# A one-batch first and last feed-forward group, and gate-up products ahead of small operations, in a fused attention and expert feed-forward kernel

## The edit

The first and the last group take one batch each, so there are nine groups of 64 steps in place of eight; START falls from step 83 to step 51. All operations of a feed-forward step that have tokens as their free size are cut to the group's width (256 or 512). Apart from that, ScalarE's high copy of the hidden tile and VectorE's product with the up-projection move to an earlier place in the step.

```diff
-    GROUPS = B // GB
+    GROUPS = B // GB + 1
...
-    START = GB * STEPS + 19
+    START = (GB - 1) * STEPS + 19
...
+        def batch_at(g, k):
+            return GB * g + k - 1
+        def places(g):
+            return [k for k in range(GB) if 0 <= batch_at(g, k) < B]
+        def width(g):
+            return N * len(places(g))
+        def tokens_of(tok, g):
+            return tok[:, places(g)[0]:places(g)[-1] + 1].rearrange("p k n -> p (k n)")
...
-        EARLY_WEIGHTS = {(1, 4): (0, 0), (1, 12): (1, 0), (1, 20): (2, 0), (2, 1): (0, 1), (2, 9): (1, 1)}
+        EARLY_WEIGHTS = {(0, 4): (0, 0), (0, 12): (1, 0), (0, 20): (2, 0), (1, 1): (0, 1), (1, 9): (1, 1)}
...
-                        mm = pe.matmul(ps[:], wt[:, c, q * P:(q + 1) * P], tok[:, c].rearrange("p k n -> p (k n)"),
+                        mm = pe.matmul(ps[:, 0:width(g)], wt[:, c, q * P:(q + 1) * P], tokens_of(tok[:, c], g),
...
-                        mm = pe.matmul(ps_o[:, c, :], wt[:, q, c * P:(c + 1) * P], hid[:],
+                        mm = pe.matmul(ps_o[:, c, 0:w], wt[:, q, c * P:(c + 1) * P], hid[:, 0:w],
...
-                act.activation(hf[:], ps_g[:], ACT.Tanh, scale=0.5).then_inc(tanh_done, 1)
+                act.activation(hf[:, 0:w], ps_g[:, 0:w], ACT.Tanh, scale=0.5).then_inc(tanh_done, 1)
...
-                dve.tensor_tensor(hf[:], hf[:], ps_u[:], ALU.mult).then_inc(hf_done, 1)
+                dve.tensor_tensor(hf[:, 0:w], hf[:, 0:w], ps_u[:, 0:w], ALU.mult).then_inc(hf_done, 1)
...
                         weights_ahead(f)
+                        if f + 1 < FSTEPS:
+                            high_of(f + 1)
...
-                    if f is not None and f + 1 < FSTEPS:
-                        high_of(f + 1)
                     name, k, d, one, _ = misc(turn, step)
...
                         gate_of(f + 1)
+                        hidden_of(f + 1)
...
-                    if f is not None and f + 1 < FSTEPS:
-                        hidden_of(f + 1)
                     if f is not None and f % EXPERT == EXPERT - 1:
                         weigh_output(f, 0)
```

More of the change, by code:

```diff
@@ L266, in f, with batches_to @@
                 return f if 0 <= f < FSTEPS else None
+        def batch_at(g, k):
+            return GB * g + k - 1
+        def places(g):
+            return [k for k in range(GB) if 0 <= batch_at(g, k) < B]
+        def batches_to(g):
+            return min(max(batch_at(g, GB), 0), B)
+        def width(g):
+            return N * len(places(g))
+        def tokens_of(tok, g):
+            return tok[:, places(g)[0]:places(g)[-1] + 1].rearrange("p k n -> p (k n)")
         def wait_for(eng, counter, nth):
@@ L293, in released @@
             if name == "y":
-                return [] if turn.closed is None else [(y_done, turn.closed * GB + k + 1)]
+                return [] if turn.closed is None or k not in places(turn.closed) else [(y_done, batch_at(turn.closed, k) + 1)]
             if name == "qq":
@@ L385, in tokens @@
         def tokens(batch):
-            g, k = batch // GB, batch % GB
+            g, k = (batch + 1) // GB, (batch + 1) % GB
             return xh[g % 2][:, :, k, :], xl[g % 2][:, :, k, :]
@@ L447, in body @@
                         first_loads()
-                    if (turn.b, step) in ((1, 6), (1, 14), (1, 22)):
+                    if (turn.b, step) in ((0, 6), (0, 14), (0, 22)):
                         load_weights((step - 6) // 8, 1)
@@ L463, in body @@
                         combine_ahead(f)
[L464 to L470, removed]
+                    for k in places(turn.closed) if turn.closed is not None else ():
+                        if step == 10 + 2 * k:
+                            load_residual(turn.closed, k)
+                        if step == 24 + 2 * k:
+                            batch = batch_at(turn.closed, k)
+                            eng.wait_ge(y_done, batch + 1)
+                            eng.dma_start(out_v[:, bass.ds(batch * QT, QT), :],
+                                          yt[k][:].rearrange("p (t n) -> p t n", n=D)).then_inc(y_out[k], 16)
             def load_weights(n, unit):
@@ L504, in load_combine @@
                 if e == 0:
-                    eng.wait_ge(cw_out.sem, 16 * GB * (g + 1))
+                    eng.wait_ge(cw_out.sem, 16 * batches_to(g))
                 wait_for(eng, wout_done, DC * (expert - 1))
-                eng.dma_start(cwb[expert % 2][:], d_cw[bass.ds(e, 1), bass.ds(g * PN, PN)]
-                              .broadcast_to([P, PN])).then_inc(cwb_in[expert % 2], 16)
+                eng.dma_start(cwb[expert % 2][:, 0:width(g)], d_cw[bass.ds(e, 1), bass.ds(batches_to(g - 1) * N, width(g))]
+                              .broadcast_to([P, width(g)])).then_inc(cwb_in[expert % 2], 16)
             def load_residual(g, k):
-                batch = g * GB + k
+                batch = batch_at(g, k)
                 eng.wait_ge(x1_out.sem, 16 * (batch + 1))
-                wait_for(eng, y_out[k], 16 * g)
+                wait_for(eng, y_out[k], 16 * (batch // GB))
                 eng.dma_start(yt[k][:].rearrange("p (t n) -> p t n", n=D),
@@ L519, in _ @@
             for k in range(GB):
-                eng.wait_ge(y_out[k], 16 * GROUPS)
+                eng.wait_ge(y_out[k], 16 * (B // GB))
             for count in (x1_out, cw_out):
@@ L658, in gate @@
                     for count in (x2T_h, x2T_l):
-                        pe.wait_ge(count.sem, GB * (f // GROUP + 1))
+                        pe.wait_ge(count.sem, batches_to(f // GROUP))
                 wait_for(pe, gate_done, f)
@@ L671, in down @@
             def down(f):
-                unit, q, at = f // FC, f % FC, f % EXPERT
+                unit, q, at, w = f // FC, f % FC, f % EXPERT, width(f // GROUP)
                 pe.wait_ge(hl_done, f + 1)
@@ L763, in tanh_of @@
                 wait_for(act, hl_done, f)
-                act.activation(hf[:], ps_g[:], ACT.Tanh, scale=0.5).then_inc(tanh_done, 1)
+                w = width(f // GROUP)
+                act.activation(hf[:, 0:w], ps_g[:, 0:w], ACT.Tanh, scale=0.5).then_inc(tanh_done, 1)
             def high_of(f):
                 act.wait_ge(hf_done, f + 1)
-                act.activation(h_hi[f % FC][:], hf[:], ACT.Copy).then_inc(hh_done, 1)
+                w = width(f // GROUP)
+                act.activation(h_hi[f % FC][:, 0:w], hf[:, 0:w], ACT.Copy).then_inc(hh_done, 1)
             def weights_high(n, unit):
@@ L858, in body @@
                         if name == "x2T":
-                            wait_for(act, u_ps, GROUP * ((turn.b - 1) // GB - 1))
+                            wait_for(act, u_ps, GROUP * (turn.b // GB - 1))
                         if name == "aT" and turn.has(0):
@@ L918, in gate_of @@
                 dve.wait_ge(tanh_done, f + 1)
-                dve.scalar_tensor_tensor(out=hf[:], in0=hf[:], scalar=1.0, in1=ps_g[:],
+                w = width(f // GROUP)
+                dve.scalar_tensor_tensor(out=hf[:, 0:w], in0=hf[:, 0:w], scalar=1.0, in1=ps_g[:, 0:w],
                                          op0=ALU.add, op1=ALU.mult).then_inc(gate_done, 1)
@@ L925, in hidden_of @@
                 dve.wait_ge(u_ps, f + 1)
-                dve.tensor_tensor(hf[:], hf[:], ps_u[:], ALU.mult).then_inc(hf_done, 1)
+                w = width(f // GROUP)
+                dve.tensor_tensor(hf[:, 0:w], hf[:, 0:w], ps_u[:, 0:w], ALU.mult).then_inc(hf_done, 1)
             def low_of(f):
                 dve.wait_ge(hh_done, f + 1)
-                dve.tensor_tensor(h_lo[f % FC][:], hf[:], h_hi[f % FC][:].bitcast(F32), ALU.subtract).then_inc(hl_done, 1)
+                w = width(f // GROUP)
+                dve.tensor_tensor(h_lo[f % FC][:, 0:w], hf[:, 0:w], h_hi[f % FC][:, 0:w].bitcast(F32),
+                                  ALU.subtract).then_inc(hl_done, 1)
             def weigh_output(f, c):
@@ L936, in weigh_output @@
                 g, e = expert // E, expert % E
+                w = width(g)
                 dve.wait_ge(d_ps, DC * f + c + 1)
@@ L940, in weigh_output @@
                 if e == 0:
-                    wait_for(dve, y_ps, GB * g)
-                    part = acc[:, c].rearrange("p k n -> p (k n)")
+                    wait_for(dve, y_ps, batches_to(g - 1))
+                    part = tokens_of(acc[:, c], g)
                 else:
                     wait_for(dve, acc_done, ADDS * g + DC * (e - 2) + c + 1)
-                    part = wout[:, c, :]
-                dve.scalar_tensor_tensor(out=part, in0=ps_o[:, c, :], scalar=0.5, in1=cwb[expert % 2][:],
+                    part = wout[:, c, 0:w]
+                dve.scalar_tensor_tensor(out=part, in0=ps_o[:, c, 0:w], scalar=0.5, in1=cwb[expert % 2][:, 0:w],
                                          op0=ALU.mult, op1=ALU.mult).then_inc(wout_done, 1)
@@ L1073, in body @@
                     if name == "y":
-                        dve.wait_ge(y_ps, turn.closed * GB + k + 1)
```

(8 more changed lines are left out.)

## What the kernel has to compute

```python
x = x + attention(layernorm(x), fside, ctx)      # 16 heads of 16; 256 keys and 256 memory slots
h = layernorm(x)
router = softmax(h @ w_router); gate_w = softmax(h @ w_gating / 0.1)
g = einsum('bsh,ehf->ebsf', h, w_gate)           # 8 experts, 256 -> 1024
u = einsum('bsh,ehf->ebsf', h, w_up)
expert_out = einsum('ebsf,efh->ebsh', silu(g) * u, w_down)
cw = router * gate_w; cw = cw / (sum(cw) + 1e-9)
out = x + einsum('ebsh,bse->bsh', expert_out, cw)
```

## Baseline

| | before |
|---|---|
| runs, us | 2821.57, 2824.51, 2820.4 |
| profiled execution, us | 2821.44 |
| its span, us | 2819.1 |
| mean granted TensorE clock | 0.992 |
| TensorE busy | 2740.4 us, 97% |
| VectorE busy | 2202.1 us, 78% |
| ScalarE busy | 1679.3 us, 60% |
| GpSimd busy | 1719.8 us, 61% |
| DMA | 252.25 MB, mean 89 GB/s |
| TensorE idle before the first up matmul (line 647), ended by VectorE line 926 | 18.0 us over the span |

### Its profile

One profiled execution on the slowest core, in us unless ns is written; L12 is line 12 of the kernel. 1 busy time (PEld: TensorE's weight loads), 2 busy tenths in 40 slices (PEclk: granted clock), 3 DMA queues, 4 the chain that ended last, 5 costly groups with the idle time before them and its releaser, 6 DMA issues.

```text
span 2819.1 us, 47288 instructions
## 1 busy us (share of the span) xinstructions
PE 2740.4 (97%) x16416; PEld 2235.2 (79%) x16416; DVE 2202.1 (78%) x3255; ACT 1679.3 (60%) x3238; POOL 1719.8 (61%) x1631
## 2 busy tenths in 40 slices
PE   6889999999999999999999999999999999999998
PEld 4668878787887878878788787878878788778887
DVE  7977788878788787877787888787887878776665
ACT  6756566565665666565665665656656565544443
POOL 5756566666666566656665665665665656654554
PEclk9999999999999999999999999999999999999999
DMA  2113223232332322333232322323323232233332
GB/s 68 35 57 96 77 91 99 90 101 73 97 97 87 105 78 91 94 94 95 83 97 80 106 89 79 102 78 106 94 76 102 74 100 90 91 105 109 105 105 82
DMA packets 251273, 252.25 MB, mean 89 GB/s; under 512 B 15904, under 2 KB 242848, under 8 KB 251040
## 3 DMA queue, kind: packets, MB, share of 16 engines
q1 hardware_dynamic: 251040, 249.25, 28.5%
HBM read 240.66 MB, written 8.52 MB: 88 GB/s over the span
## 4 chain that ended last, share of the span: by engine, by line
PE 82%; DVE 9%; issue 5%; ACT 4%; DMA 0%; POOL 0%; SPq 0%; ACTq 0%; POOLq 0%; DVEq 0%
PE ps_s L647 22%; PE ps_t L647 22%; PE ps_o L681 21%; PE ps_s L740 4%; PE ps_t L750 3%; PE ps_m L536 3%; DVE Pt_lo L1059 2%; PE ps_a L722 1%; DVE negmax L1120 1%; PE ps_a L724 1%; ACT h_hi L769 1%; PE ps_m L584 1%; DVE hf L926 1%; DVE X L1003 1%; DVE hf L919 1%
## 5 line engine op out<-in xcount | busy, mean ns | idle before, releaser
L931 DVE TENSOR_TENSOR h_lo<-hf,h_hi 128x512 fp32r<-128x512 f32 x512 | 557.9, 1090 | 355.2 <-ACT h_hi L769 350.6
L769 ACT ACTIVATE h_hi<-hf 128x512 fp32r<-128x512 f32 x512 | 323.7, 632 | 618.1 <-DVE hf L926 617.9
L1152 POOL TENSOR_TENSOR wg_lo<-stage_w,wg_hi 128x512 fp32r<-128x512 f32 x256 | 342.9, 1340 | 330.6 <-ACT wg_hi L776 327.9
L919 DVE SCALAR_TENSOR_TENSOR hf<-hf,ps_s 128x512 f32<-128x512 f32 x512 | 349.7, 683 | 199.0 <-ACT hf L764 190.9
L764 ACT ACTIVATE hf<-ps_s 128x512 f32<-128x512 f32 x512 | 306.3, 598 | 288.2 <-PE ps_s L647 171.5
L1212 POOL TENSOR_TENSOR Pt_lo<-Pt 128x512 f16<-128x512 f32 x256 | 288.5, 1127 | 251.6 <-ACT Pt L896 251.1
L681 PE MATMUL ps_o<-h_hi,wd_hi 128*128 128x512 f32 x1024 | 401.7, 392 | 1.2 <-DVE h_lo L931 1.2
L681 PE MATMUL ps_o<-h_lo,wd_hi 128*128 128x512 f32 x1024 | 400.4, 391 | 0.0
L681 PE MATMUL ps_o<-h_hi,wd_lo 128*128 128x512 f32 x1024 | 399.8, 390 | 0.0
L1152 POOL TENSOR_TENSOR wd_lo<-stage_w,wd_hi 128x512 fp32r<-128x512 f32 x256 | 341.0, 1332 | 90.7 <-ACT wd_hi L776 90.5
L926 DVE TENSOR_TENSOR hf<-hf,ps_t 128x512 f32<-128x512 f32 x512 | 347.4, 679 | 21.8 <-DVE hf L919 0.7
(11 more groups left out here) (190 smaller groups left out, 5081.5 us busy)
## 6 DMA issues: line engine op xcount, KB each, us to landing
stage_w<-in_L_ffn_w_gate_dram SPq DMA_DIRECT2D x256, 256.0 KB, 2.7
stage_w<-in_L_ffn_w_up_dram SPq DMA_DIRECT2D x256, 256.0 KB, 2.9
stage_w<-in_L_ffn_w_down_dram SPq DMA_DIRECT2D x256, 256.0 KB, 2.7
cwb<-d_cw SPq DMA_DIRECT2D x64, 256.0 KB, 3.5
X<-in_x_dram SPq DMA_DIRECT2D x32, 256.0 KB, 3.0
C<-in_fside_BxSxS_dram SPq DMA_DIRECT2D x16, 256.0 KB, 3.0
KVM<-in_ctx_dram SPq DMA_DIRECT2D x16, 256.0 KB, 2.6
d_x<-X SPq DMA_DIRECT2D x16, 256.0 KB, 2.1
```

What stands on the lines that cost most here:

```text
L769: act.activation(h_hi[f % FC][:], hf[:], ACT.Copy).then_inc(hh_done, 1)
L919: dve.scalar_tensor_tensor(out=hf[:], in0=hf[:], scalar=1.0, in1=ps_g[:], op0=ALU.add, op1=ALU.mult).then_inc(gate_done, 1)
L931: dve.tensor_tensor(h_lo[f % FC][:], hf[:], h_hi[f % FC][:].bitcast(F32), ALU.subtract).then_inc(hl_done, 1)
L1152: pool.tensor_tensor(lo[:], raw_weights(n), hi[:].bitcast(F32), ALU.subtract).then_inc(wl_done, 1)
```

## On the chip

The edit cost 2.1% of the run time.

The kernel after takes 2880.76 us in the median (2878.5 to 2881.73) against 2820.99 us before in the same comparison: ratio 1.0212, 95% interval 1.0198 to 1.0225. It is some 60 us slower; the profiled spans are 2879.5 and 2819.1 us.

The account below looks back on a forecast made before the run. TensorE was taken to bound the kernel where attention and feed-forward overlap, busy 97%. From 2821.6 us, 397 us added against 352 removed gives +45, less 8 for earlier products: about 2858 us, range 2822 to 2885.

Parts of the forecast that it names:

- What was forecast to go: 352 us: The 32 attention-only, 32 full overlapped and 32 full lone steps removed by the earlier feed-forward start: 32 x (1.67 + 5.32 + 4.0).
- the forecast's lone step of 4.0 us: A full feed-forward slice without attention, taken as 100 us / 25 steps.
- What was forecast to come: 397 us: The 64 half-wide steps beside attention at 3.7 us and 64 alone at 2.5 us: 64 x 6.2 us added.
- the weight buffer's round: Half-wide steps: one weight buffer's load 2.9 us, copy about 0.63 and GpSimd 1.37, 4.9 us for two steps.
- two copies ahead of the hidden copy: ScalarE's queue: two copies in a row precede the hidden copy; with the 4.9 us round, lone half-wide steps taken at 2.5 us.
- TensorE's floor: Half-wide steps at TensorE's pace alone: 18 matmuls, 2.1 us alone and 3.4 us beside attention, sum 5.5, just break-even.
- The earlier products: Gate-up products put ahead of small operations shorten the hidden chain; granted a gain of 8 us.
- the cap: TensorE idles only 18 us before the up-projection in the whole run, limiting what the earlier products were granted.

## Looking back

### Why the forecast of a slower kernel held, and which of its terms did not

**The main cause of the loss.** With a first and a last group of one batch, 128 half-wide steps stand where 64 full-wide ones did, each with a slice's full weight work. GpSimd's share of it, the split of the weights into high and low parts, 1.3 us for each, is what the half-wide steps pay for. With only those splits narrowed to a sixteenth in the two half-wide groups the kernel took 2815.26 us, about the 2814.98 us of the kernel before on that chip (one execution each); the half-wide step fell from 3.98 to 3.43 us beside attention and from 2.86 to 2.42 us alone, 64 x (0.56 + 0.44) = 64 us in all against a loss of 60. With only ScalarE's copies narrowed it still took 2859.17 us, and with a second hidden buffer 2875.15 us.

**How a split costs that.** Alone, the half-wide steps go mostly at the pace of a weight buffer's round, which holds 60% of the chain of work that ended last there, against 22% for the work on the hidden tile. The buffer of the up weights is loaded (2.87 us), copied (0.63) and split (1.45) once in two steps; with a wait of 0.15 us before the copy and of 0.62 us behind the gate weights' split on GpSimd that is 5.75 us, two steps of 2.86 us. With narrowed splits the round takes 4.86 us and a step 2.42 us. VectorE's low part takes 0.78 us where it meets a split and 0.43 us where it does not, but with a second hidden buffer, so that the next tanh need not wait for it, the step fell by 0.07 us only. Beside attention, VectorE, with about the same instructions, was busy 3.48 us in a half-wide step with whole splits and 2.72 us with narrowed ones; TensorE then waited 14.6 us for score maxima and 9.4 us for low parts in 240 us, and with narrowed splits 0.4 us for low parts. Narrowing a split also makes room in GpSimd's queue and shortens the buffer's round; how much of the gain each of the three gives beside attention was not told apart. A second staging buffer, which would take the load out of the round, was not tried.

**What was forecast to go: 352 us.** The forecast took off 32 attention-only steps, 32 full-wide steps beside attention and 32 full-wide steps alone, and these numbers were right. An attention-only step was taken at 1.67 us, so 53 us at the start, and 54.6 us went. With 32 x 5.32 and 32 lone steps at 4.195 us, plus 3.9 us after the last step, 363 us went; the forecast's lone step of 4.0 us, counted in one window of 100 us, was 0.2 us short.

**What was forecast to come: 397 us, and 438 came.** This is the term that was mis-sized. The forecast put a half-wide step at 3.7 us beside attention and 2.5 us alone; they are 3.98 and 2.86. For the lone step it named the right thing, the weight buffer's round, but summed it to 4.9 us for two steps: 2.9 of load, 0.63 of copy and 1.37 of split, without the waits between them, which are 0.77 us of the 5.75. Its other reason, two copies ahead of the hidden copy in ScalarE's queue, is worth at most the 0.20 us a lone step gained with narrowed copies. Beside attention the forecast took GpSimd's 1.3 us as time on GpSimd alone and gave VectorE no price for running beside it.

**TensorE's floor.** A half-wide step alone was given a floor of 2.1 us on TensorE, from 256-wide matmuls 0.118 us apart. The spacing holds in the lone half-wide phase; the timeline of TensorE in the kernel after:

```profile
2755.16 0.28 PE L702 MATMUL ps_o<-h_hi,wd_lo 128*128 128x256 f32 x1
2755.28 0.28 PE L702 MATMUL ps_o<-h_lo,wd_hi 128*128 128x256 f32 x1
2755.40 0.28 PE L702 MATMUL ps_o<-h_hi,wd_hi 128*128 128x256 f32 x1
```

But with copies and splits both narrowed the step still took 2.37 us: its hidden chain has a length of 2.30 us from one tanh to the next (five operations of 0.38 to 0.43 us and the hand-overs between them). Beside attention the floor, 3.4 us, was right: 3.42 us.

**The earlier products.** Moving the high copy and the up product forward was granted 8 us; 397 x (5.323 - 5.289) = 13.5 us came in the full-wide steps beside attention alone. Put into the kernel before without the one-batch groups, the move brought 2800.5 us against 2832.86 us on that chip, ratio 0.9885 (0.9865 to 0.9905). The forecast capped it by TensorE's 18 us of idle time before the up matmul. That wait did vanish, and a wait of like sum came up at the down matmul, yet the step got shorter: the cap was no cap. The idle time left out the clock: in the profile of the kernel before, three waits of 2.0 us were each followed by a fall of the granted clock (0.96, 0.96 and 0.94 in the 40, 40 and 30 us around them), which cost some 5 us more by these figures, an estimate; with the move the clock stayed at 1.00. Where the rest comes from is open. The two parts of the change pull against each other: the one-batch groups without the move took 2909.93 us against the same 2832.86 us, ratio 1.0277 (1.0242 to 1.0312).

The total was forecast at 37 us of loss and came to 60: 41 us more came with the half-wide steps than forecast, 11 us more went with the removed ones and 6 us more with the move; the rest is rounding. That the misses pull against each other, and the total so came nearer than its terms, is luck.

### What to carry to other kernels

Before a batch of work is cut to fill an idle stretch, list what each step does that does not shrink with the batch; here loads, copies and splits of weights stayed whole, and 32 more rounds of each of the three weight buffers cost more than the earlier start gave. Price such work on the engines that it runs beside, not only on its own, and add up a buffer's round with the waits in the queues that it passes. When two changes go in together, run each alone: here one was worth over 1% and was hidden by the other.

### What was not expected of the hardware

A half-wide VectorE operation with both inputs in SBUF took 0.42 to 0.43 us undisturbed; issued during a GpSimd split, it nearly always ended about 0.28 us after the split, and so took 0.43 to 1.44 us, most often 0.78 to 0.81, while the one with a PSUM operand held 0.42 us in the same steps. Split and low part disturb each other both ways: a split of 1.27 to 1.30 us took about 1.47 us where it was issued while a low part was still at work.

A wait of TensorE can cost more than its idle time. Each of the three waits of 2.0 us in the full-wide steps of the kernel before was followed at once by a fall of the granted clock (0.96, 0.96 and 0.94 around them, 1.00 between 500 and 1700 us); in the kernel with the one-batch groups and without the move, two of four such waits were.
